# Attention: two maxima units and three low parts beside the final products, and all 13 tiles of a head summed on GpSimd

## The edit

All 13 tiles of the heads 0 to 14 are summed by GpSimd (12 additions a head, where there were 11), and the product with ones is left to the last head. The unit that stood in step 6 moves to step 5, so step 5 has two units and step 6 only the transposed maxima. Within a step units come first. In step 5 TensorE makes one unit, the scores, the high product, the second unit and then the final products; before, the final products came first. In step 6 the transposed maxima follow the high product; before, they preceded the scores. VectorE, in step 5, makes a low part, a maximum, a low part, a maximum, a low part, and only then the final division; steps 6 and 7 have no low part left to make.

```diff
     def pooled(h):
-        return KT - 1 if h < HEADS - 1 else KT - 4
+        return KT if h < HEADS - 1 else KT - 4
...
         for n, u in enumerate(UNITS):
-            plan[end - len(UNITS) + n if h > 1 else n * end // len(UNITS)].append(("max", h, u))
+            at = end - len(UNITS) + n if h > 1 else n * end // len(UNITS)
+            plan[at - 1 if at % KT == TURN_AT else at].append(("max", h, u))
         plan[(h - 1) * KT + TURN_AT].append(("turn_max", h, None))
         plan[h * KT + OUT_AT].append(("out", h - 1, None))
+
+    for items in plan:
+        items.sort(key=lambda item: item[0] != "max")
...
                 todo = list(beside[e])
-                if todo:
+                if todo and todo[0][1] == "max":
                     shared(*todo.pop(0))
                 if e + AHEAD < TILES:
                     scores(e + AHEAD)
...
             for e in range(TILES):
                 h, t = divmod(e, KT)
-                low(e)
-                for item in beside[e]:
+                if t not in (OUT_AT + 1, OUT_AT + 2):
+                    low(e)
+                todo = list(beside[e])
+                if t == OUT_AT:
+                    for after in (e + 1, e + 2):
+                        if todo and todo[0][1] == "max":
+                            shared(*todo.pop(0))
+                        low(after)
+                for item in todo:
                     shared(*item)
```

## The computation

```python
qw = (q_in @ Wq + bq).reshape(B, M, HEADS, QSIZE)      # 16 heads of 64, q_in = layernorm(x)
kw = (k_in @ Wk + bk).reshape(B, N, HEADS, QSIZE)      # N = 1601 keys
vw = (v_in @ Wv + bv).reshape(B, N, HEADS, KSIZE)
a = jnp.einsum('bmhd,bnhd->bhmn', qw, kw) / jnp.sqrt(jnp.float32(QSIZE))
a = jnp.where(key_mask[:, None, None, :], a, -jnp.inf)
a = jax.nn.softmax(a, axis=-1)
o = jnp.einsum('bhmn,bnhd->bmhd', a, vw).reshape(B, M, HEADS * KSIZE)
x = x + o @ Wo + bo
...
gate = fp4_linear(x, w_gate)
y = fp4_linear(x, w_up)
x = x + fp4_linear(silu(gate) * y, w_down)
```

## Where the time went without the edit

| | us |
|---|---|
| time before, median of 3 runs | 701.05 |
| lowest, highest run | 700.59, 757.24 |
| profiled execution, its own time | 697.65 |
| span of its slowest core (core 5; the cores have 686.0 to 695.9) | 695.9 |
| PE busy | 631.5 (91%) |
| DVE busy | 549.6 (79%) |
| POOL busy | 446.2 (64%) |
| ACT busy | 348.8 (50%) |

### Profiler output for the unedited kernel

One profiled execution on the slowest core, in us unless ns is written; L12 is line 12 of the kernel. 1 busy time (PEld: TensorE's weight loads), 2 busy tenths in 40 slices (PEclk: granted clock), 3 DMA queues, 4 the chain that ended last, 5 costly groups with the idle time before them and its releaser, 6 DMA issues. The chain is left out here.

```text
span 695.9 us, 9737 instructions; the slowest of 8 cores (686.0 to 695.9 us)
## 1 busy us (share of the span) xinstructions
PE 631.5 (91%) x3151; PEld 520.4 (75%) x3151; DVE 549.6 (79%) x1007; ACT 348.8 (50%) x636; POOL 446.2 (64%) x392
## 2 busy tenths in 40 slices
PE   4899799988697799999999999999998974799997
PEld 4789688867584577777777777777767874799996
DVE  2399899996667788888888998888756989867675
ACT  3443123331215577777777877777874242222221
POOL 2038677734647578877778777777865554865752
PEclk9999999998989999999999999999998997999999
DMA  8778978975788855666666555554212000000001
GB/s 234 226 245 224 338 249 274 331 247 206 220 244 213 177 135 126 141 151 151 150 152 143 128 129 133 130 135 111 69 54 76 1 0 1 0 1 1 2 1 61
DMA packets 63413, 97.62 MB, mean 140 GB/s; under 512 B 6017, under 2 KB 43010, under 8 KB 63362
## 3 DMA queue, kind: packets, MB, share of 16 engines
q1 hardware_dynamic: 61138, 88.34, 46.6%
q0 software_dynamic: 2224, 8.65, 4.8%
HBM read 63.87 MB, written 32.00 MB: 138 GB/s over the span
## 5 line engine op out<-in xcount | busy, mean ns | idle before, releaser
L825 POOL TENSOR_TENSOR att_acc<-att_acc,att_p_hi 128x512 f32<-128x512 f32 x157 | 202.0, 1287 | 42.7 <-ACT att_p_hi L967 24.5
L967 ACT ACTIVATE att_p_hi<-att_s_bank 128x512 fp32r<-128x512 f32 x208 | 125.0, 601 | 70.8 <-PE att_s_bank L885 65.6
L1000 DVE TENSOR_TENSOR att_p_lo<-att_s_bank,att_p_hi 128x512 fp32r<-128x512 f32 x208 | 140.1, 674 | 9.7 <-ACT att_s_bank L969 8.8
L234 DVE TENSOR_REDUCE front_pmax<-att_c_bank 128x1 f32<-128x512 f32 x180 | 120.6, 672 | 9.6 <-PE att_c_bank L224 9.6
L969 ACT ACTIVATE att_s_bank<-att_s_bank 128x512 f32<-128x512 f32 x208 | 124.9, 600 | 0.0
L451 POOL TENSOR_TENSOR proj_a<-proj_a,proj_magic 128x1024 f32<-128x1024 f32 (+1 forms) x19 | 39.9, 2101 | 84.3 <-DVE proj_magic L639 84.2
L507 PE MATMUL proj_obank<-front_arena,proj_w_hi 128*128 128x384 f32 (+2 forms) x224 | 60.1, 350 | 9.1 <-DVE front_stage L672 7.7
L507 PE MATMUL proj_obank<-proj_w_hi,front_arena 128*128 128x512 f32 x208 | 68.2, 406 | 0.0
L884 PE MATMUL att_s_bank<-front_arena 128*128 128x512 f32 x143 | 60.6, 424 | 2.7 <-DMA front_arena<-front_nmax_rows 2.5
L885 PE MATMUL att_s_bank<-front_arena 128*128 128x512 f32 x143 | 57.3, 400 | 0.0
L895 PE MATMUL att_o_bank<-att_p_hi,front_arena 128*128 128x512 f32 x143 | 56.8, 397 | 0.0
(11 more groups left out here) (233 smaller groups left out, 1602.0 us busy)
## 6 DMA issues: line engine op xcount, KB each, us to landing
dram_v_parts<-front_stage SPq DMA_DIRECT2D x26, 512.0 KB, 5.2
front_arena<-dram_k_parts SPq DMA_DIRECT2D x33, 400.5 KB, 6.1
front_arena<-dram_v_parts SPq DMA_DIRECT2D x11, 832.0 KB, 8.8
dram_k_parts<-front_stage SPq DMA_DIRECT2D x16, 384.0 KB, 3.7
proj_a<-in_w_gate_up POOLq DMA_DIRECT2D x11, 512.0 KB, 7.1
front_arena<-dram_q_parts SPq DMA_DIRECT2D x36, 128.0 KB, 6.7
att_val<-dram_v_parts SPq DMA_DIRECT2D x5, 832.0 KB, 8.8
dram_q_parts<-front_stage SPq DMA_DIRECT2D x8, 512.0 KB, 3.5
```

The source lines that it names most:

```text
L234: return self.nc.vector.tensor_reduce(self.pmax[h % 2][:, qt, c:c + 1], bank[:], AX.X, ALU.max)
L825: nc.gpsimd.tensor_tensor(acc[h % 2][:], acc[h % 2][:], p_hi[e % HI_RING][:].bitcast(F32), ALU.add).then_inc(summed, 1)
L967: nc.scalar.activation(p_hi[e % HI_RING][:], s_bank[e % S_RING][:], ACT.Exp, scale=DH ** -0.5).then_inc(hi_made, 1)
L1000: nc.vector.tensor_tensor(p_lo[e % LO_RING][:], s_bank[e % S_RING][:], p_hi[e % HI_RING][:].bitcast(F32), ALU.subtract).then_inc(lo_made, 1)
```

## A guess before measuring

It took TensorE's order to bound the attention: 0.75 us a head gained, less 0.1 to 0.15 for the new wait, left 0.6 to 0.65, about 9 us in all, giving 692 us, range 687 to 699.

## Measured

The edit cost 1.7% of the run time.

The changed kernel is slower: against the kernel before, the ratio is 1.0168 with a 95% interval of [1.0118, 1.0217], so that a loss is clear and a loss of over 2% is not. Its profiled execution took 707.07 us against 697.65 us (1.4% more), and the median of its four runs is 719.81 us against 700.82 us.

A forecast was written before the change was run, and what follows sets the result against it.

The forecast's parts named there:

- the way to a slower kernel: In the attention, nearly full GpSimd keeps its 1.4 us wait for ScalarE: 18.9 to 19.1 us a head, about 704 us.
- The removed wait for the split of the rows: In the step of the transposed maxima, TensorE's next unit no longer waits for VectorE: 0.52 us a head with units.
- the removed product with ones: On TensorE, the product standing in for the thirteenth tile's sum goes for 15 heads: 0.23 us a head, not its modelled 0.39.
- the ceiling: In the attention, the most the change could gain: 0.75 us a head, some 10.5 us over 14 heads.
- The new wait: Ahead of the final products, TensorE waits for the first unit's maxima: 0.1 to 0.15 us a head in the steady state.
- The first charge: At the final products, TensorE ready at 418.68, VectorE's maximum ending near 419.1: 0.4 us at first.
- the relief: VectorE's 1.79 us idle during the final products takes two subtractions and a maximum, so it is less late at the next region.
- GpSimd's twelve additions fit: On GpSimd, twelve additions at 1.40 us each and the bias make about 17.5 us of a period of some 18.2.

## Looking back

### Why the prediction was wrong

The main cause of the slowdown is TensorE's clock. The change makes TensorE wait for a maximum of VectorE right ahead of the final products, twelve small products of 2.67 us in all, in 13 of the 16 heads; 0.44 us of the wait is listed as idle time. Behind them the granted clock falls from 1.00 to 0.50 (1.2 GHz instead of 2.4) for 3.4 us, in 6 to 9 heads of every core. Counted from the start of one head's final products to the next, such a head takes 20.27 us and an undisturbed head, one without such a stretch, 18.68. On the slowest core nine heads had a stretch, one of them of double length (6.8 us): 10 x 1.59 = 15.9 us lost; all else in its attention saved 4.9 us, and from the first to the last final products it took 284.77 us instead of 273.72, 11.05 us more. With the wait taken away and the rest of the change kept, by placing the final products ahead of the second unit of their step (a unit is a score product and its maximum on VectorE), no such stretch was left on seven of the eight cores (the eighth had one), a head took 18.07 us, and the fastest execution took 685.71 us, against 694.77 to 698.76 us for the three fastest of the kernel before on the same chip. With a wait added alone to the kernel before, listed with 0.2 to 0.28 us, 10 to 12 heads of a core had the stretch.

Point by point:

- **The kernel would be faster, by 9 us, at 692 us.** It was slower by 1.7% (interval 1.2 to 2.2%). The prediction counted products and waits at one clock; that a new wait could change the clock was not among its terms, nor was it the way to a slower kernel that it named. This is the step that failed most: a term that stood at nothing cost 15.9 us on the slowest core.
- **The removed wait for the split of the rows and the removed product with ones are worth 0.75 us a head (0.52 and 0.23), and that is the ceiling.** The wait in step 7 did vanish: the unit there followed in 0.31 us instead of 0.75, 0.44 us less. The product with ones was mis-sized: with the sum alone changed, a head went from 18.95 to 18.81 us, 0.14 instead of 0.23. In the full change it was worth nothing: with the new order alone, and the product kept, an undisturbed head took 18.68 us, the same as with both, and the wait was listed with 0.22 instead of 0.44 us. Nor was 0.75 us the ceiling: with the final products ahead of the second unit, and so without the new wait, a head took 0.88 us less than before (18.95 to 18.07).
- **The new wait would first be 0.4 us and settle at 0.1 to 0.15 us a head, since VectorE fills its idle time and leaves the region earlier.** The first charge was too small and the relief did not come. The maximum ends some 0.46 us after TensorE is ready, near the forecast; with 0.15 us more until the final products start, 0.60 us is lost from start to start, and it stayed at 0.59 to 0.64 us in every head that has the wait (0.44 listed). An undisturbed head gained 0.27 us (18.95 to 18.68, which is 0.88 less 0.61), not 0.6 to 0.65. The waits of VectorE between 260 and 480 us on core 4 after the change (in total, times, longest) tell why:

```profile
DVE att_inv L1022 <- PE att_c_bank L936: 14.3, 11, 1.8
DVE front_nmax_rows L1016 <- PE att_c_bank L929: 10.5, 11, 1.4
DVE front_pmax L234 <- PE att_c_bank L224: 3.9, 11, 0.8
DVE att_p_lo L1004 <- ACT att_s_bank L973: 2.1, 11, 0.2
```

  VectorE waits for the final products, for the transposed maxima and the unit behind them, and for 0.19 us a head for ScalarE. In the undisturbed head that begins at 406.80 us these are 1.20 us for the final products, 0.44 for the transposed maxima and 0.19 for ScalarE, and no other. It cannot use its idle time to get ahead, since its next work begins with the transposed maxima, which TensorE makes behind those same final products. So these pieces form one loop: 2.67 us of final products, 1.26 until VectorE begins the split of the rows, 14.59 of VectorE's row up to the end of the maximum, and 0.15 until the next final products, 18.67 us together. A product less on TensorE only lengthens TensorE's wait, as the new order with and without the product with ones shows (18.68 us both times).
- **GpSimd's twelve additions fit; the way to a slower kernel is GpSimd becoming the pace, 704 us.** The first half held: 1.40 us for an addition, and GpSimd still waited 1.35 us for ScalarE. The named danger did not come: with the sum alone changed, GpSimd was busy 188.15 of 220 us of the attention, the clock stayed at 1.00, and the time was that of before (ratio 1.0034, interval 0.9972 to 1.0095).

The Trainium skill (TensorE: Matmul & The Clock Gate, section "A second HAM failure mode: psum-queue depth-cycling") tells of a kernel in which short idle times of TensorE between groups of products let its clock swing between two levels, at a cost in throughput. The traces here agree, with some 0.2 to 0.44 us of listed idle time and 1.00 and 0.50 granted. The Trainium skill (the same page, section "Terms") gives the penalty of throttled time as roughly that time multiplied by the share of the clock taken away. By that rule 3.4 us at half the clock makes an estimate of 1.7 us; the heads show 1.59 us after the change, and 1.14 us where the wait was added to the kernel before.

What stays open: why a series of heads with the stretch begins where it does, and why the wait of 0.2 to 0.28 us alone hit more heads (10 to 12) than the wait of 0.44 us after the change (6 to 9). The length of the wait does not by itself set the count. What the traces show is that every stretch of these two kernels begins 2.0 to 3.5 us behind the start of the final products, and that those of a series begin 20.48 us apart: a head of 20.27 us (after the change) moves by 0.21 us against them and one of 20.60 us (the wait alone) by 0.12, so a series can last longer in the second. This fits the counts and was not tested.

### What to carry to other kernels

A wait of some tenths of a microsecond can have a price beyond its length when it stands right ahead of a run of small products (here 0.60 us lost in it, and 1.59 us behind it): look at where it stands, keep full products between the two where that is possible, and read the granted clock of each stretch after such a change, not just the busy share. When two engines hand work to each other once a period, follow the loop through both of them before crediting an engine with "catching up" in its idle time; taking work from an engine that waits in the loop may only lengthen its wait, as it did here.

### What the hardware showed unexpectedly

TensorE was listed as busy in 2.67 of 3.10 us just before the clock fell, and the only idle time listed there was 0.43 us. The same twelve products without that idle time never brought the clock down in the attention where it had been granted 1.00 throughout (in the kernel before, with the sum alone changed, and with the final products first), and an idle time of 0.36 us that stood 2.5 us behind them didn't either. The one such fall without a wait came on a core that was granted 0.81 at these products.
